# Mamba preparation: the products that only keep TensorE's clock up, left out at three places in each layer

### What is the reference?

```python
x = x + L0_attn(layernorm(x))
x = x + L0_xattn(ctx, layernorm(x))
x = x + L0_ffn(layernorm(x))                 # quantised MLP with a convolution
h = layernorm(x)
for l in range(2):                           # L1_attn: d = 256, d_inner = 512, n = 16, dt_rank = 64
    u = rmsnorm(h, norm_w[l])
    xs, res = split(u @ Wi[l].T + bi[l])
    xs = silu(depthwise_conv1d(xs, cw[l], cb[l]))          # 5 taps
    dlt, B, C = split(xs @ Wx[l].T, [64, 80])
    delta = softplus(dlt @ Wdt[l].T + bdt[l])
    y = selective_scan(xs, delta, -exp(A_log[l]), B, C, D[l])
    h = h + (y * silu(res)) @ Wo[l].T + bo[l]
x = x + rmsnorm(h, norm_f_w)
x = x + L1_xattn(layernorm(x), ctx, ctx, mask, side)
x = x + L1_ffn(layernorm(x))                 # mixture of experts
```

### Which lines change?

Three calls of `keep_busy` are left out: 14 products ahead of the transposes of each layer, 4 between the low-rank product and the step-size products, and 4 between these and the transposes of B and C. That is 22 products in a layer, in eight layers.

```diff
                 def mamba(l):
                     if l == 0:
                         pe.wait_ge(sem["rest_w_loaded"], 16 * N_REST)
-                    keep_busy(14, 0)
                     flip(5 + l, xn, "xn_ready", (4 * 3, 4 * 5)[l] + 1)
                     pe.wait_ge(sem["flip_sb"], at(turn, "flip_sb", 2 * (5 + l) + 2))
...
                     ins.then_inc(sem["xdbl_ps"], 1)
-                    keep_busy(4, 5)
                     pe.wait_ge(sem["low_rank_sb"], at(turn, "low_rank_sb", l + 1))
                     for m in range(DT):
                         pe.matmul(ps[:, m, :], w_dt[l][:, m * P:(m + 1) * P], low_rank[0:DTR, :], start=True, stop=True)\
                             .then_inc(sem["dt_ps"], 1)
-                    keep_busy(4, 5)
                     for tt in range(TT):
```

### What did one profiled run look like?

How to read it: one execution, slowest core, us unless ns; L and a number is a source line. 1 busy time by engine, 2 the same in 40 slices (tenths; PEclk the granted TensorE clock), 3 DMA queues, 4 the chain that set the end, 5 groups by cost and what they waited for, 6 DMA issues and landing times.

```text
span 2530.7 us, 37289 instructions
## 1 busy us (share of the span) xinstructions
PE 2244.0 (89%) x14030; PEld 1277.2 (50%) x14030; DVE 1770.5 (70%) x2350; ACT 1726.6 (68%) x3468; POOL 1038.1 (41%) x577
## 2 busy tenths in 40 slices
PE   4898999989889898998998989898898998989888
PEld 2564545562465454655255545455425654545542
DVE  4677979764467797976456779797645678879753
ACT  2556959567655795946855578694685548788667
POOL 0001838643200293853410049395250005748515
PEclk9999999989999899999999989899999998989999
DMA  7000101003100010100410001010040000010013
GB/s 219 10 1 18 42 26 42 18 9 105 51 10 1 18 51 18 50 10 10 123 32 9 1 26 42 25 43 9 17 131 9 1 1 34 34 34 34 9 47 101
DMA packets 46212, 93.03 MB, mean 37 GB/s; under 512 B 9809, under 2 KB 27857, under 8 KB 46033
## 3 DMA queue, kind: packets, MB, share of 16 engines
q1 hardware_dynamic: 46032, 90.65, 11.5%
HBM read 87.22 MB, written 3.41 MB: 36 GB/s over the span
## 4 chain that ended last, share of the span: by engine, by line
PE 62%; DVE 14%; ACT 12%; issue 9%; POOL 2%; DMA 0%; SPq 0%; ACTq 0%; DVEq 0%; POOLq 0%
PE ps L1701 18%; PE ps L1695 9%; PE ps L1733 5%; PE ps L1487 5%; PE ps L1504 4%; PE ps L1398 4%; ACT region L796 3%; PE ps L1519 3%; DVE region L976 2%; DVE region L992 2%; ACT region L628 2%; PE ps L1428 2%; PE ps L1743 2%; DVE region L985 1%; PE ps L1494 1%
## 5 line engine op out<-in xcount | busy, mean ns | idle before, releaser
L1695 PEld LDWEIGHTS ps<-ident,region 128*128 128x128 f32 x1920 | 248.7, 146 | 278.7 <-issue 222.3
L749 ACT ACTIVATE region<-region,small 128x510 f32<-128x510 f32 x512 | 368.0, 719 | 15.4 <-DVE xT L1213 9.2
L489 POOL TENSOR_TENSOR rstd<-var_eps,minus_half 128x2 f32<-128x2 f32 x56 | 44.5, 797 | 716.3 <-DVE var_eps L916 614.3
L757 ACT ACTIVATE region<-region 128x512 f32<-128x512 f32 x480 | 338.0, 707 | 0.3
L1213 DVE TENSOR_TENSOR_SCAN region<-region,ps 128x512 f32<-128x512 f32 x256 | 312.3, 1220 | 22.1 <-ACT region L749 3.9
L1695 PE MATMUL ps<-ident,region 128*128 128x128 f32 x1920 | 296.6, 281 | 31.9 <-ACT region L757 31.8
L534 POOL TENSOR_TENSOR region<-region 128x1024 f32<-128x1024 f32 x128 | 302.7, 2365 | 48.6 <-DVE region L1213 48.5
L628 ACT ACTIVATE region<-ps,region 128x256 f32<-128x256 f32 (+1 forms) x512 | 221.8, 445 | 147.4 <-DVE region L976 130.5
L1504 PE MATMUL ps<-ident,region 128*128 128x128 f32 x1408 | 206.2, 292 | 73.1 <-ACT region L612 23.7
L1701 PE MATMUL ps<-region,ident 128*128 128x512 f32 x512 | 265.1, 605 | 0.0
L548 POOL TENSOR_TENSOR region<-region 128x512 f32<-128x512 f32 x120 | 153.5, 1285 | 220.3 <-DVE region L1309 220.3
(11 more groups left out here) (257 smaller groups left out, 4266.3 us busy)
## 6 DMA issues: line engine op xcount, KB each, us to landing
region<-c_dram SPq DMA_DIRECT2D x64, 512.0 KB, 3.7
region<-gates_dram SPq DMA_DIRECT2D x256, 128.0 KB, 2.7
ctx_in<-in_ctx SPq DMA_DIRECT2D x8, 256.0 KB, 3.9
x_in<-in_x SPq DMA_DIRECT2D x8, 256.0 KB, 3.0
w_in<-in_inT SPq DMA_DIRECT2D x2, 1024.0 KB, 10.1
mask_in<-in_mask SPq DMA_DIRECT2D x8, 256.0 KB, 3.2
side<-in_side SPq DMA_DIRECT2D x8, 256.0 KB, 2.8
out<-x SPq DMA_DIRECT2D x8, 256.0 KB, 2.3
```

The lines of the kernel that those rows point to most:

```text
L749: actv.activation(dA[:, p % 2, :].rearrange("p (g t) -> p g t", g=PAIR)[:, :, 1:], delta[:, m, :].rearrange("p (g t) -> p g t", g=PAIR)[:, ...
L757: actv.activation(buT[n % 2][:, tt, :], duT[:, tt, :], ACT.Copy, scale=bT[:, tt, n:n + 1])\
L1695: ins = pe.transpose(ps[:, BU_BANK + q % 4, of(0, tt)], buT[n % 2][:, tt, m * P:(m + 1) * P], ident[:])
```

### What were the times without the change?

| | |
|---|---|
| median of three runs | 2541.98 us |
| profiled execution, its own time | 2532.52 us |
| its span, first to last instruction | 2530.7 us |
| mean granted TensorE clock | 0.962 |
| TensorE matmul busy | 2244.0 us (89%) |
| VectorE busy | 1770.5 us (70%) |
| ScalarE busy | 1726.6 us (68%) |
| GpSimd busy | 1038.1 us (41%) |
| share of TensorE in the chain that ended last | 62% |

### What was predicted before the run?

A chain across the engines, not TensorE's throughput, was taken to set the time. Eight layers x 0.6 x 2.5 us is 12 us, less 8 x 0.1 and 1 us: plus 10 us, 2552 us, range 2541 to 2567 us.

### Faster or slower?

The kernel now needs 0.64% more time.

The changed kernel takes 2558.09 us (median of four runs, 2557.7 to 2558.91) against 2541.94 us: 16.1 us more, a ratio of 1.0064 with a 95% interval of 1.0048 to 1.008. The change is slower, clear of the noise, by less than one per cent. Its profiled execution took 2557.88 us with a span of 2556.1 us, and the mean granted clock went from 0.962 to 0.944.

What follows compares the result with a forecast made beforehand.

Steps and rivals of the forecast that it cites:

- the first place: Ahead of the transposes: without the 14 products TensorE idles 3.5 us, and if the clock falls, projections begin at 1.2 GHz.
- the next 4: Between low-rank and step-size products: they cost about as much as the copy they cover; leaving them out gains some 0.1 us.
- the last 4: Between the step-size products and the transposes of B and C: they run ahead of a 4.5 us ScalarE wait, no gain.
- the short gaps at these two places: Where the two groups of 4 stood: the gaps left there should not lower the clock.
- a 4.5 us one: Idle stretch in the trace of before that lowered the clock, then 0.50 through 4.2 us of work at the scan loop's start.
- six layers in ten: Assumed share of layers whose clock falls at the new gap, as 3.5 us may not always suffice and layer 1's is shorter.
- 2.5 us a layer: Loss where the clock falls: 2.1 us as half of 4.2 us in the projections, plus slower transposes and later rises.
- 12 us less 1.8: Eight layers x 0.6 x 2.5 us, less 8 x 0.1 us of gain and 1 us hidden behind ScalarE: plus 10 us.
- The way to the other side: Clock holds and step-size products start 0.9 us early: eight layers give 7 us, 2535 us; chance of faster 0.05.

### Why was the prediction right in direction and range, and where it was wrong?

**The main cause.** Without the 14 products ahead of the transposes, TensorE's clock falls from 2.4 to 1.2 GHz in every one of the eight Mamba layers, between the end of the long wait that they leave and the input projections. These then take 15.3 to 16.8 us in place of 13.84, and ScalarE waits for them. From the first projection to the scan loop the eight layers lost 14.2 us together. With only the 14 left out the kernel took 2557.14 us (ratio 1.0068); with only the two groups of 4 left out it took 2538.92 us (ratio 0.9991, no loss). The change as a whole gave 2558.09 us, 16.1 us more.

**Right: the direction, the place, and the mechanism but for what makes the clock fall.** The prediction said slower, 2552 us in a range of 2541 to 2567 us, through a fall of the clock at the first place alone. It held, rightly, that the 14 products end before the rows are ready, so that leaving them out gains nothing; that the next 4 gain 0.1 us; and that the last 4 lie ahead of a wait. The way from the low-rank product to the step sizes fell from 4.75 to 4.65 us with just the 4s left out, and the wait before the scan's transposes grew from 4.3 to 5.3 us in the changed kernel, so nothing was gained there. That the short gaps at these two places don't lower the clock held in seven layers of eight with only the 4s left out; in the eighth the step-size products, behind a wait of 0.68 us, took 4.5 us in place of 3.6 at a mean clock of 0.80.

**Wrong: how easily the clock falls.** The prediction compared the new idle gap, 3.5 us, with a 4.5 us one that had lowered the clock, and gave it six layers in ten. It was eight in eight, and the gap alone was the wrong thing to look at. In six of the eight layers the clock was still at 1.00 when the gap ended; in the layer with 3.54 us of waiting it stayed there through the transposes too and fell in the 0.85 us wait behind them (0.53). With 7 products kept, the gaps were only 1.9 and 1.3 us, and still all eight layers were slow (2556.02 us, ratio 1.0061). So the 2.6 us behind the gap, with 1.5 us of transposes in them, did not keep the clock up here; the stretch up to the projections has to be looked at as a whole. With 21 products, which leave no gap, no layer was slow.

**Nearly right: the price.** 2.5 us a layer was forecast. The projections grew by 17.45 us in eight layers, 2.2 us each, and about 0.4 us of that came back behind them: 14.2 us net from the first projection to the scan loop, against 12 us less 1.8 in the sum. With all eight layers the prediction's own sum would have been 20 less 1.8, 18.2 us. So part of its nearness is luck: too few layers and a somewhat too high price for each pulled against each other. The Trainium skill, "TensorE: Matmul & The Clock Gate", section "HAM oscillation — how this bites in real kernels", puts the extra time at the slow time times (1 − 1.2/2.4), that is half of it. By that rule the trace agrees: a stretch of 16.74 us at a mean clock of 0.82 has lost 18% of it, 3.0 us, and measured 2.9 us over the 13.84 us of before.

**Missed: the median of before isn't the time of its one trace.** The prediction added to the median of before as if its layers always ran at full clock, because the one trace at hand showed that. That execution, 2532.52 us, lay below all 38 later runs of the same kernel, 2533.38 to 2542.77 us. In a kernel with all 14 products in place and only the 4s left out, the projections of one layer in eight were slow; with the 14 left out in the second layers only, so were two of the four first layers, which kept theirs. With 3 products added between the transposes and the projections, inside a 0.84 us wait, no layer fell, and the time was 2532.74 us against 2539.26 us (ratio 0.9975). So this small filling saves 6.5 us of the median of before, and the change, 16.1 us above before, is some 23 us slower than that kernel, each difference taken against before timed beside it. That before loses this time by falls in some of its layers fits these runs, but isn't shown: the one kept trace of before has no slow layer, and the trace with the 3 products added, its slowest run, is 5.8 us longer than that one.

**Missed: the stages elsewhere.** Between the traces 11.2 us of the 25.4 lie outside the preparations. The way from one turn's second scan loop to the next turn's projections took 453.9 and 453.8 us in place of 450.2 in two turns of three, at a lower granted clock, in code that is the same but for the last few microseconds. In the first turn it was the other way round: 450.6 us after the change, 452.6 us before. It isn't tied to falls in the preparation: with 21 products in place of 14 no preparation was slow, and the three ways took 453.4, 454.0 and 452.2 us. Nor does it need a change of the code. Up to the first projections the changed kernel and the one with only the 14 left out run the same instructions, and they took 221.2 and 217.3 us; before, with products that end before they could hold anything up, took 218.5 us. So the same instructions take a few microseconds more or less from execution to execution. The Trainium skill has, in "TensorE: Matmul & The Clock Gate" under "What's actually happening", that the same kernel shows a different number of slow products from run to run, by the phase of the clock gate at its start. The spread of 9 us in the runs of before fits that, but no kept trace shows two executions of one kernel. How much of the 11.2 us the change causes stays open. With only the 14 left out, and with 7 kept, all three ways took 453.7 to 454.0 us; with the 14 left out in the second layers only they took 453.8, 450.2 and 450.2 us. A run that only shifts a turn, with no other difference, wasn't tried.

**The way to the other side did not come.** It asked that the clock hold and that the step sizes start 0.9 us earlier; they started 0.1 us earlier, for the low-rank copy was what they waited for.

### What carries over to other kernels?

Before you drop products that only keep TensorE busy, look at the granted clock over the whole thin stretch up to the next heavy work, short transposes included, and not at the idle gap alone: here 7 of 14 products were worth next to nothing, and 3 in the last 0.84 us wait were worth 0.25%. Filling that ends before the data arrive is free; filling that ends after it (21 instead of 14) holds the work back, by 0.2 to 0.9 us a layer here. One trace of a kernel whose runs spread over 9 us is one draw; compare its own time with the timed median before adding a sum to it.

### What did the runs show of the hardware that was not expected?

- In one layer the clock stayed at 1.00 through a plain wait of 3.54 us and 1.67 us of transposes behind it, and fell only in the next wait, of 0.85 us (0.53). In another, also after 3.5 us, it had fallen 0.3 us before the wait ended. In the kernel with 7 products it fell in the same place after a wait of only 1.94 us (0.98 in the transposes, 0.50 in the 0.87 us behind them).
- Identical work fell or didn't: with 14 products and a wait of 0.42 us behind them, one layer took 13.84 us for its projections and another of the same run 15.54 us.
- The losses don't add by place. With the 14 left out in four layers of eight the projections lost 13.6 us of the 17.45 (124.29 and 128.15 against 110.70 us), but the time rose by a ratio of 1.0025 only, against 1.0064. Outside the preparations its trace took 2232.2 us, against 2243.9 us in the changed kernel and 2232.7 us before.
